# Gathered rows written straight to their place, y rows kept beside them, and two engines' loops written out with constant waits

## The diff under test

The gathers read their indices from `dst_i` itself and write straight to `xdst`; `gx`, `gidx` and all copies out of them are gone. The y rows of a group are written over its rows in `xdst`, and the targets go to a `sidx` with a place for every tile, so nothing of the edge stage waits for a scatter to land but the scatters themselves. POOL's whole program and ACT's edge loop are written out without loops, and their waits have constants in place of registers. DVE waits for all gathers once before the edge stage, and for a store of the node stage before it writes `onehot`.

```diff
@@ -101,8 +101,6 @@
         hT = sb("hT", [P, QUADS, QUAD * P])
         stat = sb("stat", [P, XSLOTS, BATCH, 6])
         chain = sb("chain", [P, XSLOTS, 8, BATCH])
-        gx = sb("gx", [P, GSLOTS, QUAD, D])
-        gidx = sb("gidx", [P, XSLOTS, QUAD], I32)
         xdst = sb("xdst", [P, ET, D])
 
 
@@ -113,13 +111,12 @@
         hTe = spare[:, 2:4, :]
         msg = xs[:, 3, 0:2 * QUAD, :].rearrange("p t f -> p (t f)").rearrange("p (s c) -> p s c", s=2)
         hne = sb("hne", [P, 2, QUAD, D])
-        ysb = sb("ysb", [P, RING, QUAD, D])
         srcg = sb("srcg", [P, RING, WINDOW + QUAD])
         clash = sb("clash", [P, RING, QUAD])
         eqs = sb("eqs", [P, QUAD, (WINDOW + 1) * P], BF16)
         flags = sb("flags", [P, ET])
         off = sb("off", [P, ET])
-        sidx = sb("sidx", [P, RING, QUAD], I32)
+        sidx = sb("sidx", [P, ET], I32)
         keys = sb("keys", [P, ET])
 
 
@@ -163,10 +160,8 @@
         relu_done = [sem(f"relu_done{q}") for q in range(QUADS)]
         lin_done = [sem(f"lin_done{q}") for q in range(QUADS)]
         added = [sem(f"added{q}") for q in range(QUADS)]
-        gidx_ready = sem("gidx_ready")
+        gathered_early = sem("gathered_early")
         gathered = [sem(f"gathered{s}") for s in range(GSLOTS)]
-        xdst_by_act = sem("xdst_by_act")
-        xdst_by_dve = sem("xdst_by_dve")
 
         attr_loaded = [sem(f"attr_loaded{s}") for s in range(RING)]
         e_chain = sem("e_chain")
...
@@ -293,7 +287,7 @@
                     sp.wait_ge(z_done, g + 1)
                     load_attr(g + RING, gm)
                 sp.wait_ge(y_ready, g + 1)
-                sp.dma_start(y_by_group[g], ysb[:, gm, :, :]).then_inc(y_stored[gm], 16)
+                sp.dma_start(y_by_group[g], xdst[:, bass.ts(g, QUAD), :]).then_inc(y_stored[gm], 16)
 
             sp.wait_ge(out_stored[1], STORES[1])
             for g in range(RING):
@@ -342,95 +336,64 @@
 
 
             group_no = pool.alloc_register("group_no")
...
             round_no = pool.alloc_register("round_no")
...
+
+            def norm(b, q):
+
+                s = b % XSLOTS
+                pool.wait_ge(rstd_ready, b + 1)
+                if b:
+                    pool.wait_ge(turned[q], b)
                 for k in range(QUAD - POOL_NORM[q], QUAD):
                     t = q * QUAD + k
                     last = nc.gpsimd.tensor_scalar(hn[:, q, k, :], xs[:, s, t, :], chain[:, s, 6, t:t + 1],
                                                    chain[:, s, 7, t:t + 1], ALU.mult, ALU.add)
                 last.then_inc(hn_by_pool, 1)
 
...
+            def gather(g, k):
+                t = g * QUAD + k
                 nc.gpsimd.indirect_dma_start(
...
+                    xdst[:, t, :], None, x,
+                    bass.IndirectOffsetOnAxis(ap=dst_i[:, t:t + 1], axis=0)
+                    ).then_inc(gathered_early if g < RING else gathered[g % GSLOTS], 16)
+
+            def node_step(b):
+                norm(b, 2)
+                gather(b, 0)
+                norm(b, 3)
+                gather(b, 1)
+                if b < LAST:
+                    norm(b + 1, 0)
+                gather(b, 2)
+                if b < LAST:
+                    norm(b + 1, 1)
+                gather(b, 3)
+
+            norm(0, 0)
+            norm(0, 1)
+            for b in range(NB):
+                node_step(b)
 
 
             for s in range(XSLOTS):
                 pool.wait_ge(out_stored[s], STORES[s])
             pool.wait_ge(dump_stored, 16)
 
...
+            def scatter(g, k):
+
+                t = g * QUAD + k
+                if k == 0:
+                    pool.wait_ge(y_ready, g + 1)
+                    pool.wait_ge(sidx_ready, g + 1)
+                if t >= IN_FLIGHT:
+                    pool.wait_ge(scattered[(t - IN_FLIGHT) % QUAD], 16 * ((t - IN_FLIGHT) // QUAD + 1))
+                nc.gpsimd.indirect_dma_start(
+                    out, bass.IndirectOffsetOnAxis(ap=sidx[:, t:t + 1], axis=0),
+                    xdst[:, t, :], None, compute_op=ALU.add).then_inc(scattered[k], 16)
+
+            for g in range(NG):
                 for k in range(QUAD):
...
+                    scatter(g, k)
 
 
             pool.wait_ge(lidx_ready, 1)
@@ -655,8 +612,6 @@
                 norm(b + 1, s1, 0)
                 relu_quad(b, 2)
                 norm(b + 1, s1, 1)
-                if s % 2:
-                    put(b - 1, i, s - 1)
                 relu_quad(b, 3)
 
 
@@ -692,15 +647,13 @@
             e_norm(0, 0)
             relu_z(0, 0)
 
-            def y_rows(g, gm, reused):
+            def y_rows(g):
+
                 act.wait_ge(y_done, g + 1)
-                if reused:
-                    act.wait_ge(landed, g - 3)
-                    act.wait_ge(y_stored[gm], 4 * (g - gm))
-                nc.scalar.activation(ysb[:, gm, :, :].rearrange("p t f -> p (t f)"), ps[:, 3, :],
+                nc.scalar.activation(xdst[:, bass.ts(g, QUAD), :].rearrange("p t f -> p (t f)"), ps[:, 3, :],
                                      ACT.Copy).then_inc(y_ready, 1)
 
-            def edge_step(g, gm, pair, more, root_n, reused):
+            def edge_step(g, gm, pair, more, root_n):
 
                 act.wait_ge(e_turned, g + 1)
                 nc.scalar.activation(hTe[:, gm % 2, :], ps[:, 2, :], ACT.Relu).then_inc(e_hT, 1)
@@ -708,26 +661,21 @@
                     relu_z(g + 1, (gm + 1) % 2)
                     e_norm(g + 1, (gm + 1) % RING)
                 if isinstance(g, int) and g == 0:
-                    y_rows(0, 0, False)
+                    y_rows(0)
                 elif isinstance(g, int) and g == 1:
-                    put(LAST, LAST // XSLOTS, LAST % XSLOTS)
+                    pass
                 else:
-                    y_rows(g - 1, (gm + RING - 1) % RING, reused)
+                    y_rows(g - 1)
                 if root_n:
                     e_root(pair + 1, ((gm + 2) % RING) // 2, root_n)
 
             def peeled(g):
                 root_n = 0 if g % 2 or g + 2 >= NG else QUAD * min(2, NG - g - 2)
-                edge_step(g, g % RING, g // 2, g + 1 < NG, root_n, g >= 5)
-
-            for g in range(6):
+                edge_step(g, g % RING, g // 2, g + 1 < NG, root_n)
+
+            for g in range(NG):
                 peeled(g)
-            with act.Fori(1, (NG - 5) // RING) as i:
-                for g in range(2, RING + 2):
-                    edge_step(i * RING + g, g % RING, i * 2 + g // 2, True, 0 if g % 2 else 2 * QUAD, True)
-            for g in range(NG - 3, NG):
-                peeled(g)
-            y_rows(NG - 1, (NG - 1) % RING, True)
+            y_rows(NG - 1)
 
 
         @block.vector
...
@@ -950,10 +890,8 @@
                                                    op0=ALU.min, op1=ALU.mult).then_inc(off_ready, 1)
 
                 def target():
-                    if reused:
-                        dve.wait_ge(landed, g - 3)
                     dve.wait_ge(off_ready, g + 1)
-                    nc.vector.tensor_tensor(sidx[:, gm, :], group_off, srcg[:, gm, WINDOW:], ALU.add).then_inc(sidx_ready, 1)
+                    nc.vector.tensor_tensor(sidx[:, bass.ds(g * QUAD, QUAD)], group_off, srcg[:, gm, WINDOW:], ALU.add).then_inc(sidx_ready, 1)
 
                 return put_off, target
 
...
@@ -1031,8 +962,7 @@
                 if t < 2 * QUAD:
                     if t == 0:
 
-                        dve.wait_ge(xdst_by_act, 3)
-                        dve.wait_ge(xdst_by_dve, 3)
+                        dve.wait_ge(gathered_early, 16 * QUAD * RING)
                     e_bn(t // QUAD, t // QUAD, t % QUAD)
                 elif t == 2 * QUAD:
                     dve.wait_ge(e_loaded, E_PREP)
@@ -1063,11 +993,13 @@
                 add_quad(LAST, LAST % XSLOTS, q)
             dve.wait_ge(src_ready, 4)
             dve.wait_ge(out_stored[3], STORES[3])
+            for s in range(GSLOTS):
+                dve.wait_ge(gathered[s], 16 * QUAD * len([g for g in range(RING, NG) if g % GSLOTS == s]))
             for g in range(RING):
                 peeled(g)
             with dve.Fori(0, (NG - 9) // LOOP) as i:
                 for g in range(RING, RING + LOOP):
-                    edge_step(i * LOOP + g, g % RING, i * RING + g // 2, 2 * QUAD, True, True, True)
+                    edge_step(i * LOOP + g, g % RING, i * RING + g // 2, 2 * QUAD, True, True)
             for g in range(RING + (NG - 9) // LOOP * LOOP, NG):
                 peeled(g)
 
@@ -1093,6 +1025,7 @@
             link(nc.vector.tensor_scalar(pos[:, 1, :], slot_row[:, 0:TOP], cnt[:, 2:3], 1.0, ALU.add, ALU.add))
             link(nc.vector.tensor_tensor(pos[:, 2, :], pos[:, 1, :], pos[:, 0, :], ALU.mult))
             link(nc.vector.tensor_scalar(pos[:, 3, :], pos[:, 2, :], 1.0, None, ALU.subtract))
+            dve.wait_ge(out_stored[4], STORES[4])
             for k in range(TOP):
```

(31 more changed lines are left out.)

## The program it belongs to

```python
h = jnp.maximum(_layernorm(x, axis=-1), 0.0)
W = relu(edge_attr @ mlp_w1 + mlp_b1) @ mlp_w2 + mlp_b2
messages = W * h[dst]
agg = segment_sum(messages, src, num_segments=h.shape[0])
out = x + (h + agg) @ lin_w + lin_b
```

## Where the time went without the edit

| | us |
|---|---|
| time, median of 3 runs | 768.11 (767.86 to 768.77) |
| span of the profiled execution | 766.2 |
| TensorE busy in it | 624.0 (81%) |
| DVE busy | 577.5 (75%) |
| ACT busy | 497.0 (65%) |
| POOL busy | 626.0 (82%) |

### Its profile

One profiled execution on the slowest core, in us unless ns is written; L12 is line 12 of the kernel. 1 busy time (PEld: TensorE's weight loads), 2 busy tenths in 40 slices (PEclk: granted clock), 3 DMA queues, 4 the chain that ended last, 5 costly groups with the idle time before them and its releaser, 6 DMA issues.

```text
span 766.2 us, 15522 instructions
## 1 busy us (share of the span) xinstructions
PE 624.0 (81%) x3649; PEld 453.3 (59%) x3649; DVE 577.5 (75%) x2590; ACT 497.0 (65%) x1179; POOL 626.0 (82%) x700
## 2 busy tenths in 40 slices
PE   2999999999999999999998677758776877877310
PEld 2878787877877787777655444434443544454210
DVE  7999999999999999999698565565656566564501
ACT  4899989989989989998677354444435444543200
POOL 4788888888888888888478888888888888888883
PEclk9999999999999999999999988896887698788655
DMA  8689888888898898985557555556555665655541
GB/s 310 228 322 330 309 328 323 321 322 315 318 336 319 315 331 322 327 314 213 203 99 120 73 87 80 91 72 94 85 79 79 88 92 72 92 76 81 76 35 17
DMA packets 79301, 147.36 MB, mean 192 GB/s; under 512 B 9623, under 2 KB 60492, under 8 KB 66990
## 3 DMA queue, kind: packets, MB, share of 16 engines
q1 hardware_dynamic: 44574, 121.26, 44.4%
q0 software_dynamic: 34704, 25.85, 24.7%
HBM read 69.67 MB, written 77.40 MB: 192 GB/s over the span
## 4 chain that ended last, share of the span: by engine, by line
PE 45%; DMA 25%; POOL 10%; issue 8%; DVE 7%; ACT 2%; DVEq 0%; POOLq 0%; ACTq 0%; SPq 0%
DMA out_dram<-ysb,sidx 24%; PE ps L483 20%; PE ps L475 13%; POOL out_dram L422 9%; PE ps L485 7%; DVE stat L837 2%; PE ps L492 2%; PE ps L551 2%; PE ps L535 1%; ACT hne L676 1%; PE ps L544 1%; DVE xs L832 1%; DVE stat L920 1%; ACT hn L630 1%; POOL hn L363 0%
## 5 line engine op out<-in xcount | busy, mean ns | idle before, releaser
L422 POOL DMA_INDIRECT out_dram<-ysb,sidx x196 | 305.7, 1560 | 69.6 <-issue 41.2
L630 ACT ACTIVATE hn<-xs,chain 128x128 f32<-128x128 f32 x539 | 231.8, 485 | 1.2 <-DVE chain L824 1.2
L368 POOL DMA_INDIRECT gx<-x_dram,gidx x196 | 191.0, 974 | 41.0 <-issue 39.6
L483 PE MATMUL ps<-lw_sb,hT 128*128 128x128 f32 x1568 | 210.5, 278 | 0.0
L483 PEld LDWEIGHTS ps<-lw_sb,hT 128*128 128x128 f32 x1568 | 191.3, 193 | 2.5 <-issue 1.0
L837 DVE BATCH_NORM_STATS2 stat<-xs 128x6 f32<-128x128 f32 x784 | 178.0, 274 | 1.4 <-DMA xs<-x_dram 1.4
L832 DVE TENSOR_TENSOR xs<-ps,xs 128x512 f32<-128x512 f32 x196 | 134.5, 686 | 15.9 <-PE ps L485 11.3
L475 PE MATMUL ps<-ident,hn 128*128 128x128 f32 x784 | 129.5, 289 | 16.3 <-ACT hn L630 13.5
L676 ACT ACTIVATE hne<-xdst,chain 128x128 f32 (+1 forms) x196 | 80.4, 482 | 84.9 <-DVE chain L824 84.9
L363 POOL TENSOR_SCALAR hn<-xs,chain 128x128 f32<-128x128 f32 x245 | 115.1, 477 | 15.6 <-DVE chain L824 8.3
L475 PEld LDWEIGHTS ps<-ident,hn 128*128 128x128 f32 x784 | 83.3, 142 | 62.6 <-issue 48.3
(11 more groups left out here) (106 smaller groups left out, 554.3 us busy)
## 6 DMA issues: line engine op xcount, KB each, us to landing
xs<-x_dram SPq DMA_DIRECT2D x48, 1024.0 KB, 7.2
out_dram<-xs SPq DMA_DIRECT2D x48, 1024.0 KB
y_dram<-ysb SPq DMA_DIRECT2D x49, 256.0 KB, 2.5
xs<-attr_t_dram SPq DMA_DIRECT2D x49, 100.0 KB
gx<-x_dram,gidx POOLq DMA_INDIRECT x196
out_dram<-ysb,sidx POOLq DMA_INDIRECT x196, 3.4
xs<-x_dram SPq DMA_DIRECT2D x2, 512.0 KB, 3.9
out_dram<-xs SPq DMA_DIRECT2D x4, 256.0 KB
```

Of the source, the lines that this page charges most:

```text
L368: nc.gpsimd.indirect_dma_start(gx[:, s % GSLOTS, k, :], None, x, bass.IndirectOffsetOnAxis(ap=gidx[:, s, k:k + 1], axis=0)).then_inc(gathe ...
L422: nc.gpsimd.indirect_dma_start(out, bass.IndirectOffsetOnAxis(ap=sidx[:, s, k:k + 1], axis=0), ysb[:, s, k, :], None, compute_op=ALU.add). ...
L483: nc.tensor.matmul(ps[:, QUADS + q, k * P:(k + 1) * P], hT[:, q, k * P:(k + 1) * P], lw_sb[:, :], start=(k == 0), stop=False, skip_group_c ...
L630: last = nc.scalar.activation(hn[:, q, k, :], xs[:, s, t, :], ACT.Identity, bias=chain[:, s, 7, t:t + 1], scale=chain[:, s, 6, t:t + 1])
```

## A guess before measuring

The prediction took TensorE to bound the node stage and POOL's row of scatters the edge stage. It summed 768.1 - 0.3 (node stage) - 0.3 (first scatter) = 767.5 us, range 765.8 to 768.9.

## Timing with the edit

Change in run time: -0.46%.

The changed kernel takes 765.71 us (764.91 to 766.43, 6 runs) beside 768.48 us for the kernel before in the same measurement: a ratio of 0.9954, 95% interval 0.9938 to 0.9969. It is 2.8 us or so faster, just under the forecast range, and of a size that the forecast gave a chance of 0.17.

The account below looks back on a forecast made before the run.

Parts of the forecast that it names:

- The node stage is TensorE's, and POOL has 53 us to spare there: Node stage, 20 to 380 us: TensorE, busy 357.17 of 360.00 us, is the limit; POOL has 53 us spare.
- At most 2.8 us can come, TensorE's idle time, and 0.3 of it will: Node stage: removing copies can gain at most TensorE's 2.8 us of idle time; 0.3 us of it was counted.
- The copies of the gathered rows on ACT and DVE cost nothing: Node stage: the 49 removed row copies lie on ACT and DVE, which have 39 and 16 us to spare.
- The gaps of 0.30 us between scatters are neither register nor loop time: Edge stage: back-to-back gathers also stand 0.30 us apart, so the scatter cadence of 1.866 us and its 363.8 us stay.
- The strongest rival: Edge stage: gaps between scatters are partly register waits, falling from 0.30 to 0.17 us; 25 us gained, 742 us; faster-side chance 0.17.
- The freedom of ACT and DVE in the edge stage is off the path: Edge stage: ACT and DVE no longer waiting for scatters to land does not shorten the kernel.
- With constant waits POOL starts the first scatter some 0.3 us sooner: Start of edge stage: DVE makes the first targets as before; constant waits let POOL scatter some 0.3 us sooner.

## Afterwards

### Why the prediction was wrong

The main cause of the gain is that POOL, not TensorE, set the pace of the node stage before the change (the end of that stage sets when the first scatter can start, and so the end of the kernel), and that writing out POOL's program with constant waits took POOL's work down to TensorE's. A batch (16 tiles) took POOL 7.33 us without a wait; TensorE needs 7.19, which is its distance from batch to batch in nearly all batches of the fastest kernels. With only POOL's node stage written out and its waits made constant, everything else as before and the index copies kept, the kernel took 765.33 us beside 768.87 (ratio 0.9957, interval 0.9942 to 0.9972); the whole change gave 0.9954. In the last third of the stage, where nothing else held either of these two kernels, a batch took 7.33 us before and 7.19 with POOL's part written out. POOL's gap ahead of its first gather fell there from 0.36 to 0.17 us. Whether the register, the extra wait instructions or the loop costs these 0.19 us was not separated.

That the two kernels gained the same is in part chance. In the first half of the stage POOL's part alone gained little (7.34 to 7.32 us a batch), because a second limit, described below, held it; the changed kernel is at that second limit all through, at 7.28 us. The changed kernel with that limit taken away as well took 761.38 us, and the kernel before with the same edit 768.35 us.

- **The node stage is TensorE's, and POOL has 53 us to spare there: the step that failed.** TensorE busy 357.17 of 360.00 us was taken as proof of the limit, and POOL's 307.27 us busy as proof of slack. But issue gaps of 0.16 to 0.36 us ahead of nearly every gather belong to POOL's work as much as the busy time does: 38.5 us in that window, before the smaller gaps. Counted by what it waited for, POOL waited for another engine 1.4 us in the 280 us from 60 to 340, all of it in one pause. The right reading was to take a batch on POOL from start to start, 7.33 us on average with no wait in it, as the sign that POOL was full.
- **At most 2.8 us can come, TensorE's idle time, and 0.3 of it will: the 0.3 was mis-sized, and the 2.8 is no bound.** The stage gave 2.6 us (first scatter at 381.85 us where it was 384.42), which stayed under 2.8 by chance: the same stage ended 6.3 us earlier than before (first scatter at 378.10) in the changed kernel when one DVE instruction was issued ahead of a sum instead of behind it. TensorE's busy time does not show waits of some 0.1 us per batch: from 20 to 380 us it was busy 359.47 us at 7.28 us a batch, and 358.86 in that faster kernel at 7.19. The distance between equal matmuls does show them, and so does their count in the window (2538 before, 2554 after, 2569 in the faster kernel).
- **The copies of the gathered rows on ACT and DVE cost nothing: right.** With them kept, and POOL's part alone written out without the index copy, the kernel took 765.80 us.
- **The gaps of 0.30 us between scatters are neither register nor loop time, so the row of scatters keeps its 1.87 us each: right.** They are 0.30 us still; the row took 365.47 us where it was 365.67. The strongest rival, that they fall to 0.17 us and the time to 742 us, did not come about: two gathers back to back with nothing between them already stood 0.30 us apart before, and the scatters still do with constant waits.
- **The freedom of ACT and DVE in the edge stage is off the path: right.** ACT's last y rows are written at 592 us, and the kernel ends at 763. In all ten kernels profiled, 381.4 to 381.9 us pass from the first scatter to the end, whatever stands in the edge stage.
- **With constant waits POOL starts the first scatter some 0.3 us sooner: wrong, and small.** The targets it needs are written from 380.82 us and scattered from 381.85, 1.03 us; before it was 383.32 and 384.42, 1.10 us. Of the predicted 0.3 us 0.07 came.

What the change left is a second limit. After it a batch takes TensorE 7.28 us and not 7.19, because of a loop. It runs from TensorE's third group of four tiles over DVE's sum and the DVE instruction behind it, `total`, which adds up the variances, and on over ACT's square root, the next normalised tile and the relu, back to TensorE. `total` takes 0.33 to 0.42 us in nearly every batch of the changed kernel in place of 0.17:

```profile
205.32 0.37 DVE L748 SCALAR_TENSOR_TENSOR chain<-chain 128x16 f32<-128x16 f32 x1
```

With `total` issued ahead of that sum the changed kernel took 761.38 us; the same edit on the kernel before gave 768.35 us beside 770.00, since there POOL held the pace. Which of the two limits binds also depends on how POOL's work lies in time against DVE's: with one index copy put back, POOL still had 14.2 us of waits and yet the kernel took 769.69 us, as `total` then took 0.44 to 0.55 us in most batches; with `total` issued early the same copy cost nothing (761.53 us). So in the changed kernel writing out POOL's program gained nothing as long as the copy was kept. With the rest of the kernel as before, the same POOL program, copy included, gained the whole 3 us. Why `total` stayed short there from the pause to the end of the stage, and for only eight batches on end in the other kernel, was not found.

That `total` is stretched by POOL is read from when it happens. In the kernel before, one pause of POOL of 1.39 us shifted it against DVE, and `total`, 0.25 to 0.40 us in nearly every batch until then, took 0.16 to 0.19 us in all that followed. Three other kernels show the same at their pause. No run took POOL's normalisation away. The Trainium skill, SBUF — State Buffer, section "SBUF: two separate sides", says that VectorE and GpSimd share one pair of ports under an exclusive lock, that a VectorE instruction with two SBUF inputs takes part in it against a GpSimd operation that reads SBUF, and that the loser blocks for the whole instruction of the other. `total` has two SBUF inputs and POOL's normalisation reads SBUF. The 0.53 us of a `total` beside such a normalisation, in the changed kernel with one index copy put back, agrees with a block; but it stands in the trace 0.23 us before that normalisation begins, where by the rule that the first comer gets the pair it should have gone through. The trace doesn't say when it really began to read.

### What to carry to other kernels

Compare engines by a round of their own work from start to start, gaps of issue included, and not by busy shares: POOL at 85% busy was the limit, at 7.33 us a batch beside TensorE's 7.19. When two engines are within a few per cent of each other, a saving on either is worth only the distance to the next limit, so look for that one first: the change on POOL gave 2.6 us, and one DVE instruction moved out of a loop another 3.8 (first scatter at 378.10 us where it was 381.85). Taken alone, in the kernel before, that DVE edit gave only 0.8 us of the first scatter. A buffer that freed ACT and DVE to run ahead of a full POOL gave nothing here.

### What the runs showed of the hardware that was not expected

- On POOL the first gather of a batch started 0.36 us after the normalisation where an explicit wait and a wait against a register stood ahead of it, and 0.17 us after it with one constant wait or none. Two indirect DMAs back to back stand 0.30 us apart with either kind of wait.
- A DVE instruction of 128x16 elements with two SBUF inputs takes 0.17 us or up to 0.55 us by where it falls beside POOL's work, and the kernel can stay for dozens of batches in one of the two phases: the written-out kernel that kept its index copy ran at 7.19 us a batch over most of its last 20 batches, after an uneven first part of 7.19 to 7.56.
- All seven kernels that copy indices in the node stage have one pause of POOL of 1.0 to 1.4 us ahead of a gather, between 222 and 256 us; the three without the copy have none. What causes it was not found. With `total` early and one copy it cost nothing, as POOL was ahead of TensorE.
- The length of the scatters did not change with the load of the other engines: 1.56 us in the median with ACT and DVE held back and with them free.
